# A two-layer gated cross-attention kernel on eight cores: everything behind the last context batch rewritten as one block

### Which function is being tuned?

```python
x = x + tanh(g_xattn[0]) * L0_xattn(layernorm(x), ctx)      # 16 heads of 16, then relu MLP 256-512-256
# L0_ffn, on hidden = layernorm(x):
q = (hidden @ Wq + bq).reshape(B, S, 8, 64)
q = (q - q.mean((0, 1, 2))) / sqrt(q.var((0, 1, 2)) + 1e-5) * gamma + beta      # over all batches
s0, s1 = l2norm(q[..., :32]) @ l2norm(key0).T, l2norm(q[..., 32:]) @ l2norm(key1).T
ts0, ti0 = top_k(s0, 4); ts1, ti1 = top_k(s1, 4)
w = softmax(all 16 sums of ts0 and ts1); idx = ti0 * 32 + ti1
out = einsum(up[idx], gelu(einsum(down[idx], hidden)) * w)
x = x + tanh(g_ffn[0]) * out
x = x + tanh(g_xattn[1]) * L1_xattn(layernorm(x), ctx)      # 8 heads of 64, Wo, bo
x = x + tanh(g_ffn[1]) * einsum over 16 blocks of (layernorm(x) @ w1[e]) @ w2[e]
```

### What does the change do?

The three blocks become one. `TAIL` gets its own list for each of the last batches. In the step of batch 15 the down projection of own batch 1 moves ahead of the values, into bank 6; its queries are computed later, directly into a bank, and scaled from there (`own_q_full`, `qbias`). Own keys and values are 14 products in one list: those of own batch 0 are placed between the parts of the tail and the statistics, those of own batch 1 behind the first key scores. `z` is formed transposed, as `Wq^T gram`, and multiplied by a transposed copy of `Wq` that is loaded (`wqfT`), so that a row sum on VectorE replaces eight small products. The gram matrix goes without batch 15, whose share is taken from its own queries, squared. There are 13 expert products in steps and 3 late ones, the last of which is loaded once the first is done. The work on both batches' selection keeps its instructions in a slightly other order.

```diff
-        HOSTS = [b for b in range(B + 1) if b not in (0, 6, 11)]
+        HOSTS = [b for b in range(B) if b not in (0, 6, 11)]
-        STEPS = range(1, B + 1)
+        STEPS = range(1, B)
+        OWN = [(i, kind, n) for i in range(NB) for kind, count in (("K", 4), ("V", 3)) for n in range(count)]
+        OWN_BANK = [3, 4, 0, 3, 4, 0, 1, 2, 0, 1, 2, 0, 1, 2]
...
 # SyncE
+                sp.wait_ge(late_full, 1)
                 load_experts(LATE[-1])
...
 # GpSimd
+                reciprocal_norms(0)
+                cosines(0)
+                split_lo(pool, B + 1, ctx_hi, ctx_lo)
+                reciprocal_norms(1)
+                cosines(1)
...
 # ScalarE
+                act.wait_ge(o_full, B)
+                nc.scalar.activation(oTp[:], bank(6, 4, S), ACT.Copy).then_inc(o_free, 1)
...
+                drain_own(0)
+                for k in range(4):
+                    act.wait_ge(h_part, k // 2 + 1)
+                    nc.scalar.activation(hT[:, k, :], bank(7 - 4 * (k // 2), 2, S)[:, k % 2, :], ACT.Relu, bias=b1s[:, k:k + 1]).then_inc(h_relu, 1)
...
+                nc.scalar.activation(qsq15, bank(7, 4, S + 1)[:, :, 0:S], ACT.Square).then_inc(squared, 1)
+                drain_own(1, 2, 3)
...
+                nc.scalar.activation(qn[:, 0], qall[:, :, 0:S], ACT.Identity, scale=qscale, bias=qshift).then_inc(qn_ready[0], 1)
+                drain_own(4, 5)
+                act.wait_ge(filled, 1)
+                drain_scores(0)
+                drain_own(6)
+                split_hi(act, B + 1, ctx_loaded, ctx_hi)
...
+                weigh_exponentials(0)
+                drain_scores(1)
+                drain_own(7, 8, 9, 10, 11, 12, 13)
+                weigh_exponentials(1)
...
 # VectorE
+                dve.wait_ge(gram_full, 1)
+                nc.vector.tensor_tensor(gram[:], bank(0, 2, D), gram[:], ALU.add).then_inc(gram_added, 1)
+                divide(B - 1)
...
+                dve.wait_ge(mu_summed, 1)
+                nc.vector.tensor_scalar(xTe[:, :, S:S + 1], bank(5, 2, 1), -1.0, None, ALU.mult).then_inc(mu_ready, 1)
+                dve.wait_ge(keyr_ready, 1)
+                for i in range(4):
+                    q = slice(32 * i, 32 * i + 32)
+                    nc.vector.tensor_scalar(keyd[q, q], keys[q, :], keyr[q, :], None, ALU.mult).then_inc(keyd_ready, 1)
+                dve.wait_ge(keyT_full, 1)
+                nc.vector.tensor_copy(keyT, psum[:, 5, 32:160]).then_inc(keyT_ready, 1)
+                dve.wait_ge(y15_full, 1)
...
+                nc.vector.scalar_tensor_tensor(xs[:, B - 1, :], bank(6, D, parts=S), tgate[0:S, 0:1], xs[:, B - 1, :],
+                                               ALU.mult, ALU.add).then_inc(y15_added, 1)
...
+                def weighted_squares(i):
+                    dve.wait_ge(z_full, 2 * i + 2)
+                    then(nc.vector.tensor_tensor(wz[:, 2 * i:2 * i + 2, :], bank(1 + i, 2, D), wqfTs[:, 2 * i:2 * i + 2, :], ALU.mult))
+                    nc.vector.reduce_sum(wzs[:, 2 * i:2 * i + 2], wz[:, 2 * i:2 * i + 2, :], AX.X).then_inc(wz_ready, 1)
...
-                largest(0)
-                square_norms(1)
-                mark(0)
-                largest(1)
-                keep(0)
-                softmax(0)
+                largest(0)
+                mark(0)
+                split_mix(dve, B + 1, ctx_hi, ctx_mix)
+                keep(0)
+                square_norms(1)
+                softmax(0)
...
                 weigh(0)
-                mark(1)
+                largest(1)
                 after_ffn(0)
+                mark(1)
                 keep(1)
...
 # TensorE, step of batch 15
+                        pe.wait_ge(o_free, b)
+                        own_transposes(1, 6, down_full)
...
+                        tscores(b, 2)
+                        pe.wait_ge(down_free, 1)
...
+                        expert_product(b, 1)
+                        pe.wait_ge(down_free, 2)
                         values(b)
...
 # TensorE, behind it (gram of batch 14, then this)
+                own_products(0)
...
+                z_block(0)
...
+                z_block(1)
+                pe.wait_ge(keyd_ready, 4)
+                nc.tensor.transpose(psum[:, 5, 32:160], keyd, ident[:]).then_inc(keyT_full, 1)
+                z_block(2)
+                z_block(3)
...
+                own_products(1)
+                pe.wait_ge(agg_ready, 1)
+                pe.wait_ge(keyT_ready, 1)
+                nc.tensor.matmul(psum[:, 5, 8:12], samedim[:], agg, start=True, stop=True).then_inc(summed, 1)
+                own_products(2)
+                pe.wait_ge(agg_ready, 2)
+                nc.tensor.matmul(psum[:, 5, 16:20], samedim[:], spreads, start=True, stop=True).then_inc(summed, 1)
+                own_products(3, 4, 5)
...
+                key_scores(0)
+                pe.wait_ge(wz_ready, 2)
+                own_products(6)
...
+                key_scores(1)
+                own_products(7, 8, 9, 10, 11, 12, 13)
                 pe.wait_ge(n2_ready, NB)
                 late_expert(LATE[0])
-                fill(12, 5)
                 put_gates(0)
                 fill(2, 5)
+                pe.wait_ge(weights_loaded, 3 * 16)
                 put_ffn(0)
                 late_expert(LATE[1])
                 put_x3(0)
-                fill(2, 5)
-                pe.wait_ge(own_free, 7)
+                late_expert(LATE[2])
+                pe.wait_ge(own_free, 14)
                 for b in range(NB):
-                    queries(b)
+                    head_queries(b)
```

More of the change, by code:

```diff
@@ L146, in need @@
                 eng.wait_ge(s, value)
-        TAIL = ["nat", "oT", "hT", "y", "gram"]
-        OWN_AT = {B - 3: 0, B - 2: 1}
-        OWN_TAIL = TAIL[:4] + ["x2T", "down", "qf", "gram"]
+        TAIL = [["nat", "oT", "hT", "y", "gram"] for t in range(B)]
+        TAIL[B - 3] = ["nat", "oT", "hT", "y", "x2T", "down", "qf", "gram"]
+        TAIL[B - 2] = ["nat", "oT", "hT", "y"]
+        TAIL[B - 1] = ["nat", "oT", "x2T", "qf"]
         def stages(b):
             return [0 <= b + i < B for i in (0, 1, 2, 3, -1)]
-        HOSTS = [b for b in range(B + 1) if b not in (0, 6, 11)]
+        HOSTS = [b for b in range(B) if b not in (0, 6, 11)]
         LATE = range(len(HOSTS), B)
@@ new lines, in program @@
+        small = sb("small", [128, 60]); keysq = sb("keysq", [128, NKEY])
+        sq, agg, dev, spreads, chan, wzs, ssq, qbias = (small[:, 4 * i:4 * i + 4] for i in (0, 1, 3, 4, 5, 6, 7, 8))
+        left = small[:, 8:12]
+        mean, varq, rstdq, qscale, qshift, keyn, keyr = (small[:, 36 + i:37 + i] for i in range(7))
+        beyond = small[0:S, 43:44]; warm = small[0:S, 44:45]
+        n2s = xroom[:, 3072:3104].rearrange("p (m g) -> p m g", m=NB); rn = xroom[:, 3104:3136].rearrange("p (m g) -> p m g", m=NB)
@@ new lines, in program, with sb1 @@
+        den, rdn = xroom[:, 3136:3152], xroom[:, 3152:3168]
+        negmax, den1, rden1 = (xroom[:, 3168 + H1 * i:3168 + H1 * i + H1] for i in range(3))
+        with ExitStack() as early:
+            def sb1(name, shape):
+                return early.enter_context(nc.sbuf_tensor(name, shape, F32R))
+            kstack = sb1("kstack", [128, 2, 2, 4, MP]); qstack = sb1("qstack", [128, 2, 2, 4, 2, S])
+            khi = sb1("khi", [128, 2, 2, MP]); klo = sb1("klo", [128, 2, 2, MP])
+            qhi = sb1("qhi", [128, 2, 2, 2, S]); qlo = sb1("qlo", [128, 2, 2, 2, S])
@@ L267, in program, with a3, t3, f3 @@
+        topped = sem("topped"); marked_ready = sem("marked_ready"); picked = sem("picked")
+        gw_ready = sem("gw_ready")
+        A3 = ["q"] + [f"s{i}" for i in range(H1)]
+        F3 = ["sc", "gT", "y2", "x3T", "oT", "y", "x4T", "out"]
+        def a3(name, b):
+            return divmod(b * len(A3) + A3.index(name), 3)[::-1]
+        def t3(h, b):
+            return (H1 * b + h) % 2, (H1 * b + h) // 2
+        def f3(name):
+            return F3.index(name)
         STACKS = 24 * 16
@@ new lines, in _ @@
+                drain_own(6)
+                split_hi(act, B + 1, ctx_loaded, ctx_hi)
+                act.wait_ge(own_q_full, 1)
+                for c in range(4):
+                    last = nc.scalar.activation(qn[:, 1, c, :], bank(3, 4, S)[:, c, :], ACT.Identity, scale=qscale, bias=qbias[:, c:c + 1])
+                last.then_inc(qn_ready[1], 1)
+                act.wait_ge(qn_ready[1], 1)
+                nc.scalar.activation(qsq[:, 1], qn[:, 1], ACT.Square).then_inc(qsq_ready, 1)
+                weigh_exponentials(0)
@@ new lines, in _ @@
+                drain_scores(1)
+                drain_own(7, 8, 9, 10, 11, 12, 13)
+                weigh_exponentials(1)
+                drain(0, "gT", gT[:], bank(6, 2, S))
+                drain(0, "x3T", xT[:], bank(6, 2, S))
+                for b in range(NB):
+                    exponential(b, 0)
+                    exponential(b, 1)
+                    if b >= 1:
+                        drain(b - 1, "oT", oT[:], bank(5 + b, 4, S))
```

(109 more changed lines are left out.)

829 lines of the change are left out of this document (349 added, 480 removed).

### What did one profiled run look like?

How to read it: one execution, slowest core, us unless ns; L and a number is a source line. 1 busy time by engine, 2 the same in 40 slices (tenths; PEclk the granted TensorE clock), 3 DMA queues, 4 the chain that set the end, 5 groups by cost and what they waited for, 6 DMA issues and landing times. The chain is left out here.

```text
span 470.7 us, 10810 instructions; the slowest of 8 cores (465.9 to 470.7 us)
## 1 busy us (share of the span) xinstructions
PE 436.0 (93%) x4237; PEld 375.8 (80%) x4237; DVE 317.7 (67%) x667; ACT 211.9 (45%) x463; POOL 123.6 (26%) x206
## 2 busy tenths in 40 slices
PE   7879799999999999999999999998988989998896
PEld 7768688889888788888988789886867868786685
DVE  4698187877878778787877888768411336996332
ACT  5424245636365473654636466362542132305440
POOL 5334033423223234231432243320110103411000
PEclk9987899999999999999999999999998997989999
DMA  7258796574856756567595644656320050000000
GB/s 180 84 121 217 156 226 173 126 207 118 203 178 151 186 132 162 163 159 186 130 254 161 171 104 101 192 155 171 114 91 0 1 201 2 0 2 0 1 1 17
DMA packets 47808, 58.83 MB, mean 125 GB/s; under 512 B 8894, under 2 KB 42382, under 8 KB 47758
## 3 DMA queue, kind: packets, MB, share of 16 engines
q1 hardware_dynamic: 46926, 57.51, 46.5%
q10 hardware_dynamic: 832, 0.63, 0.6%
HBM read 30.28 MB, written 0.20 MB: 65 GB/s over the span
## 5 line engine op out<-in xcount | busy, mean ns | idle before, releaser
L701 DVE TENSOR_REDUCE mx<-psum 100x4 f32<-100x1444 f32 (+1 forms) x72 | 106.6, 1489 | 18.3 <-PE psum L908 18.2
L547 ACT ACTIVATE prob<-psum 120x800 f32<-120x800 f32 (+1 forms) x96 | 75.4, 845 | 25.6 <-PE psum L929 25.6
L929 PE MATMUL psum<-qstack,kstack 128*122 128x200 f32 x384 | 56.6, 283 | 2.5 <-ACT prob L547 1.6
L974 PE MATMUL psum<-e 128*128 128x256 f32 x224 | 55.9, 394 | 0.0
L929 PEld LDWEIGHTS psum<-qstack,kstack 128*122 128x122 f32 x384 | 48.5, 186 | 6.7 <-ACT prob L547 5.4
L860 PE MATMUL psum<-wctx,cparts 128*122 128x256 f32 (+1 forms) x255 | 46.1, 313 | 1.3 <-POOL cparts L237 1.2
L974 PEld LDWEIGHTS psum<-e 128*128 128x128 f32 x224 | 41.6, 195 | 7.0 <-issue 2.1
L860 PE MATMUL psum<-cparts,wctx 128*128 128x362 f32 x180 | 40.7, 361 | 1.8 <-DVE klo L675 1.8
L947 PE MATMUL psum<-prob,v 120*32 120x100 f32 (+1 forms) x1536 | 36.8, 250 | 2.7 <-issue 2.7
L860 PEld LDWEIGHTS psum<-wctx,cparts 128*122 128x122 f32 x255 | 36.6, 193 | 2.9 <-POOL cparts L237 1.4
L947 PEld LDWEIGHTS psum<-prob,v 120*32 120x32 f32 (+1 forms) x1536 | 33.0, 109 | 5.3 <-issue 3.4
(11 more groups left out here) (230 smaller groups left out, 758.4 us busy)
## 6 DMA issues: line engine op xcount, KB each, us to landing
kstack<-khi SPq DMA_DIRECT2D x128, 90.5 KB, 3.3
e<-in_w1T SPq DMA_DIRECT2D x16, 512.0 KB, 4.2
e<-in_w SPq DMA_DIRECT2D x16, 512.0 KB, 5.9
qstack<-qhi SPq DMA_DIRECT2D x128, 50.0 KB, 2.0
kstack<-klo SPq DMA_DIRECT2D x64, 90.5 KB, 3.3
ctx<-in_ctxT SPq DMA_DIRECT2D x15, 361.0 KB, 4.1
qstack<-qlo SPq DMA_DIRECT2D x64, 50.0 KB, 2.0
xs<-in_x SPq DMA_DIRECT2D x4, 200.0 KB
```

The source lines that it names most:

```text
L547: nc.scalar.activation(prob[0:MSIZE[mc], mc, 8 * h:8 * h + 8, :].rearrange("p (g j) s -> p g (j s)", g=2), psum[0:MSIZE[mc], 2 * h:2 * h + ...
L701: nc.vector.reduce_max(mx[:, 8 * c + 2 * q + a:8 * c + 2 * (q + heads):2], psum[0:S, q:q + heads, 0:M], AX.X).then_inc(quad_free, 1)
L929: last = nc.tensor.matmul(bank(2 * h + q // 2, 4 * S, parts=MWIDE)[:, 2 * S * (q % 2):2 * S * (q % 2) + 2 * S], kstack[:, b % 2, h, q, chu ...
L974: last = nc.tensor.matmul(bank(bk, D), e1[:, e % 2, k, 128 * mo:128 * mo + 128], e2[:, e % 2, k, :], start=k == 0, stop=k == 3)
```

### How fast was the old version?

| what | value |
|---|---|
| median of 3 runs | 469.52 us (469.13 to 472.72) |
| the profiled execution | 472.39 us |
| its span on the slowest core | 470.7 us |
| TensorE matmul busy | 436.0 us, 93% |
| VectorE busy | 317.7 us, 67% |
| ScalarE busy | 211.9 us, 45% |
| GpSimd busy | 123.6 us, 26% |
| mean granted clock of TensorE, slowest core | 0.971 |

### What was predicted before the run?

From the last attention values on, it took the kernel as one chain bound by latency, order and two joins. About 20 us gained, less 3 to 4 stall and perhaps 1 to 2 low clock, netted -16: 453.5 us, range 449.5 to 459.

### What happened to the run time?

Change in run time: -3.2%.

The changed kernel takes 0.9675 of the time before (95% interval 0.9636 to 0.9714), so it is faster by 3.3%: 453.37 and 454.93 us, against a median of 469.9 us before.

The account below looks back on a forecast made before the run.

Parts of the forecast that it names:

- 20 us gained: Last values to first top-8 search, 46 us before: about 10 us up to the residual, then 15 us instead of 25.5.
- 4 given back: In the selection, where own keys and values and three late expert products share TensorE: loss leading to net -16.
- The last values come 1 us later: End of batch 15's attention values: about 1 us later, as the second own batch's down product now precedes them.
- the residual comes 10 us sooner: Residual of batch 15: near 363 us instead of 372.4, since own keys and values no longer sit in between.
- No engine is full: From the last values on: nearly one chain, bounded by latency, order and two joins between blocks, not by a full engine.
- The key block: In VectorE's queue it stands before the residual of batch 15, which loses 2.5 us.
- From residual to search 15 us instead of 25.5: Batch 15's residual to first search: 3 norm, 3 query product, 5 mean, variance and root, 4 affine, key product and drain.
- 3 to 4 us of stall in the selection: Own products end some 13 us into the selection; then the first late product holds up the gates, the third the head queries.
- 1 to 2 for the low clock: A phase at the low clock, where five key matmuls take 1.85 us, may add 1 to 2 us.
- the selection's work is left almost as it is: From the search on: VectorE's selection and eight heads twice, some 73 us to the end, almost unchanged.
- The third late product holds up the head queries: In the selection, behind the own products: part of the 3 to 4 us stall; late products take 3.6 us each.
- The other side: Own products wholly at low clock, gates, third expert's load and head queries slip, front gains only 8 us: 471 us; slower: 0.01.

### Why the prediction came out as it did

Main cause: the kernel is 3.3% faster because the chain from the last attention values to the first top-8 search became 22.8 us shorter, 11.3 of it from the last values to the residual of batch 15 (20.7 to 9.4 us) and 11.5 from there to the search (25.5 to 14.0 us). Of that the selection gave back 7.9 us on the slowest cores. The predicted time (453.5 us) fits the measured 453.4 and 454.9, but as a sum of two terms that were both too small and whose errors nearly cancelled, which is luck: 20 us gained against 22.8, 4 given back against 7.9. (The prediction's own parts of what is given back, 3 to 4 of stall and 1 to 2 for the clock, add up to 4 to 6; its sum uses the 4.) "Own products" are the keys and values of the second layer for the core's own two batches; the low clock is 1.2 GHz, a granted clock of 0.50.

- **The last values come 1 us later, since the second own batch's down product precedes them.** Wrong. From one batch's values to the next this step took 15.0 us after and 15.2 before at full clock (16.8 to 18.4 on three cores of before with a spell of low clock). By the traces, the product (1.02 us) went into waiting time: TensorE waited 1.40 us in that step before and 0.50 us after.
- **With own products out of the way the residual comes 10 us sooner.** Right mechanism, slightly small: 11.3 us. Putting five of these products back ahead of the MLP cost 4.8 us on every core. Another 6.3 us, by the traces alone, lie ahead of the first transposition, where the second own batch's down projection, its queries and the Gram matrix had stood between the values and it (7.0 us before, 0.6 after), and 1.5 us are a spell of low clock that six of the eight cores had there before and none has now; no run undid either. These parts come from different kernels and overlap, so they are not a sum. The own products also have to go somewhere useful. With the tail put first in the old three-block kernel and everything else left, the two MLP products ran at the low clock (3.73 us each), and the kernel took 476.4 and 476.8 us, slower than the 469.8 us before. In the new order they stand in the gaps of the chain and keep TensorE at the full clock.
- **"No engine is full" on this chain.** Not as the windows have it: before, TensorE was busy 19.93 of 22.7 and 23.07 of 25.5 us in the two stretches. It was nearly full, but largely with work that was not on the chain, so order was the lever all the same.
- **The key block (four small scalings and a transposition of the selection's keys) ahead of the residual loses 2.5 us.** As the trace has it: y is complete at 354.6, the residual starts at 356.9, 2.3 us later.
- **From residual to search 15 us instead of 25.5.** Measured 14.0, in parts as forecast: on core 4 the norm took 2.6, the query product 3.0, mean, variance and root 5.2, affine, key product and drain 3.2 us, where 3, 3, 5 and 4 were said. Forming three quarters of z (`Wq^T gram`) behind batch 15 again gave 17.9 at full clock, so z ahead of that batch carries 3.9; both joins put back gave 15.8, so they carry 1.8. The remaining 5.8 us were not isolated. In that stretch every core of the kernel before spent 6.8 us at the low clock, with own key products of 1.85 us where the new kernel's take 1.08; that is part of it, by the traces alone.
- **3 to 4 us of stall in the selection, and 1 to 2 for the low clock.** This term was mis-sized: 4.7 us on cores at full clock, and 3.2 more on the slower ones, which dip to the low clock once or twice. The first late expert product ahead of the gates holds them up as forecast: with three quarters of each late product left out, the way from search to residual was 2.6 us shorter, and 2.1 at full clock. What the prediction missed stands in its sentence that the selection's work is left almost as it is. VectorE's marking for own batch 1 had moved behind the residual, and there it no longer filled VectorE's wait for TensorE (5.50 us on the slowest core). With the marking moved back alone, residual to mask was 8.6 to 9.3 us instead of 11.3 to 13.0, the selection at full clock 1.8 to 2.4 us shorter, and the kernel took 451.3 us in the median. The own products weighed less than the sentence suggests, as most of that work stood in the selection before: new there are ten key matmuls, own batch 1's query product and one expert product.
- **The third late product holds up the head queries.** On four of the eight cores it did: there it ran at the low clock (5.33 us) and VectorE waited 2.33 us for the head queries. On the other four it took 3.64 us and the wait was 0.64. With the marking moved back that wait was 0.65 to 1.30 us on cores at full clock, so this product would be the next limit.
- **The other side (own products wholly at the low clock, only 8 us gained in front)** did not come about. Five of the eight cores did run a part of them at that clock, and it cost them 1.5 to 3.1 us up to the first own residual.

The Trainium skill, page "TensorE: Matmul & The Clock Gate", section "Part 1: The HAM clock gate", says that the slow clock is TensorE's default and that activity releases it. The traces here agree: with the own products taken out of the gaps TensorE was busy 0.97 of 5 us, and the next 5 us were granted 0.50.

### What carries over to other kernels?

When a chain of small dependent steps sets the end, the question for each piece of independent work is not only whether it is off the chain but in which gap it stands: the same five products cost 4.8 us in the chain and about half a us at most in its gaps, and with them gone from the gaps the clock fell. A reordering on one engine should be read against the other engine's queue at that point; 2.65 us of work moved behind a wait of 5.50 us lost its cover. A forecast that names both what is gained and what is given back should be checked term by term, since here a right total hid two wrong terms.

### What did the runs show of the hardware that was not expected?

**A pause of TensorE that belongs to no program.** In the profiled execution of the kernel before, seven of eight cores paused 1.3 to 2.7 us in the middle of the first batch's values, with nothing to wait for, and those seven needed longer for the first step (21.6 to 24.6 us) than the 20.5 of the one that did not pause. Timeline of core 5:

```profile
50.51 1.58 PE L947 MATMUL psum<-prob,v 120*32 120x100 f32 x63
...
54.78 0.97 PE L947 MATMUL psum<-prob,v 120*32 120x100 f32 x33 [2.69 <-issue]
```

The same products of the kernel after, core 7, ran through:

```profile
50.33 2.28 PE L1387 MATMUL psum<-prob,v 120*32 120x100 f32 x96
```

The slowest core after reached its last values 4.2 us sooner than the slowest before, and 3.7 of that lie in this first step (24.6 and 20.9 us). The pause is not tied to the change: the old kernel with its tail reordered has the same program up to there, and none of its cores paused; one core of the changed kernel paused 0.49 us; and the new kernel with the marking moved did pause, on three cores, this one the longest (timeline of core 5):

```profile
53.73 1.34 PE L1387 MATMUL psum<-prob,v 120*32 120x100 f32 x33 [3.44 <-issue]
```

On the page of the kernel before, the instruction queue is this row:

```profile
q8 instruction: 34, 0.56, 0.5%
```

In its trace that queue moved no block between 16.2 and 52.2 us, and the pause began at 52.1; after the change a block was moved at 45.0. On the core of the kernel before that hardly paused (0.18 us) it came at 47.2, and on the one that paused 3.44 us at 51.0. So these seem to be instructions fetched only when they were needed; that is read from the rows and was not tried. The Trainium skill, page "Advanced Engine Details and Errata", section "ISA Cache", gives lines of 16 KB, that is 256 instructions. The trace agrees in size: 34 transfers with 0.56 MB are 16 KB each.

**Four cores of eight at 0.81 of the clock to the end.** With three quarters of z moved behind batch 15 and warm-up products in their place, cores 2, 3, 6 and 7 were granted 0.81 throughout the last 75 us, and mask to end took 52.4 to 52.6 us on them, not 47.8.
